# Histogram order swapped in an edge-sorting GNN kernel, and one fill of node rows issued in the next stage

**Trace summary.** One profiled execution on the slowest core, in us unless ns is written; L12 is line 12 of the kernel. 1 busy time (PEld: TensorE's weight loads), 2 busy tenths in 40 slices (PEclk: granted clock), 3 DMA queues, 4 the chain that ended last, 5 costly groups with the idle time before them and its releaser, 6 DMA issues. The chain is left out here.

```text
span 14380.9 us, 86025 instructions
## 1 busy us (share of the span) xinstructions
PE 2558.5 (18%) x17725; PEld 1847.0 (13%) x17725; DVE 6924.8 (48%) x9974; ACT 4726.9 (33%) x5307; POOL 10024.2 (70%) x10181
## 2 busy tenths in 40 slices
PE   7688888600000000100000100000100000000000
PEld 3366666400000000100000100000100000000000
DVE  8677777698444444444444444444444444211112
ACT  7666666576222222222222222222222222111111
POOL 2277777644777776777776777776777776677776
PEclk9977777655555555555555555555555555555555
DMA  8033333486333333333333333333333333111111
GB/s 322 17 111 112 111 111 112 138 323 239 87 94 94 95 97 74 87 96 94 94 95 77 86 96 94 94 94 76 87 94 96 94 94 79 35 42 41 40 40 37
DMA packets 1412762, 1438.93 MB, mean 100 GB/s; under 512 B 1074228, under 2 KB 1158900, under 8 KB 1397988
## 3 DMA queue, kind: packets, MB, share of 16 engines
q1 hardware_dynamic: 1017094, 694.29, 17.8%
q0 software_dynamic: 347104, 503.20, 14.9%
q10 hardware_dynamic: 48510, 240.90, 4.1%
HBM read 925.19 MB, written 512.45 MB: 100 GB/s over the span
## 5 line engine op out<-in xcount | busy, mean ns | idle before, releaser
L1479 POOL DMA_INDIRECT arena<-node_rows,ea x6272 | 5943.1, 948 | 2037.1 <-issue 2002.5
L1566 DVE SCALAR_TENSOR_TENSOR arena<-ea,arena 128x1120 f32<-128x1120 f32 x224 | 299.4, 1337 | 3904.1 <-DMA arena<-node_rows,ea 3904.1
L900 POOL DMA_INDIRECT edge_rows_by_src<-rows_pl,pos_pl x1568 | 1635.9, 1043 | 512.2 <-issue 472.4
L1479 POOL DMA_INDIRECT arena<-source_rows,pair_i x1568 | 1479.5, 944 | 545.9 <-issue 500.0
L1617 DVE TENSOR_TENSOR_SCAN v<-banks,v 128x1421 f32<-128x1421 f32 (+1 forms) x280 | 869.7, 3106 | 1450.3 <-ACT v L1501 1442.6
L1713 PE MATMUL banks<-ident,vc 128*49 128x128 f32 x6 | 2.5, 422 | 8186.1 <-DVE diag L1729 8186.1
L1511 ACT ACTIVATE banks<-d 128x28 f32<-128x28 f32 x224 | 44.5, 198 | 4228.4 <-DVE d L1597 4228.4
L1713 PEld LDWEIGHTS banks<-ident,vc 128*49 128x49 f32 x6 | 0.9, 157 | 8187.7 <-issue 8187.7
L1523 ACT COPY so<-v 128x1372 f32<-128x1372 f32 (+1 forms) x280 | 760.0, 2714 | 181.4 <-DVE v L1617 181.4
L1572 DVE TENSOR_TENSOR_SCAN banks<-banks,qi 128x1392 f32<-128x1392 f32 x224 | 686.7, 3066 | 7.7
L1501 ACT COPY v<-arena 128x1344 f32<-128x1344 f32 x56 | 137.6, 2457 | 1317.1 <-DMA arena<-source_rows,pair_i 1317.1
(11 more groups left out here) (351 smaller groups left out, 12120.3 us busy)
## 6 DMA issues: line engine op xcount, KB each, us to landing
state_rows<-so ACTq DMA_DIRECT2D x336, 700.0 KB, 3.3
arena<-fill_rows SPq DMA_DIRECT2D x280, 672.0 KB, 11.5
ea<-edge_rows_by_src SPq DMA_DIRECT2D x224, 574.0 KB, 5.4
arena<-node_rows,ea POOLq DMA_INDIRECT x6272
er<-edge_rows_by_src SPq DMA_DIRECT2D x37, 2408.0 KB, 9.9
dst_fill_rows<-zeros_cn SPq DMA_DIRECT2D x56, 1134.0 KB
new_d_pl<-dst_fill_rows SPq DMA_DIRECT2D x196, 324.0 KB
arena<-edge_rows_by_src SPq DMA_DIRECT2D x19, 2408.0 KB, 9.8
```

What stands on the lines that cost most here:

```text
L900: nc.gpsimd.indirect_dma_start(out=wide, out_offset=bass.IndirectOffsetOnAxis(ap=pos[q][:, j:j + 1], axis=0), in_=rows[q][:, j, :], in_off ...
L1479: nc.gpsimd.indirect_dma_start(out=out, out_offset=None, in_=src, in_offset=bass.IndirectOffsetOnAxis(ap=idx, axis=0)).then_inc(m["g_lande ...
L1566: nc.vector.scalar_tensor_tensor(gh[:, :, 0:RBF], ea[h][:, :, 0:RBF], 0.1, gh[:, :, 0:RBF], ALU.mult, ALU.add).then_inc(m["rows_used"][h], 1)
```

**Timings so far.**

| quantity | value |
|---|---|
| time, median of 3 runs | 14420.36 us (14415.06 to 14446.65) |
| profiled execution, its own time | 14382.77 us |
| profiled execution, span | 14380.9 us |
| POOL (GpSimd) busy in the span | 10024.2 us (70%) |
| DVE / ACT / PE busy | 6924.8 / 4726.9 / 2558.5 us |
| POOL busy, window 340 to 450 us (second histogram) | 25.36 of 110 us |
| POOL busy, window 450 to 590 us (second histogram) | 0.00 of 140 us |
| POOL busy, window 1000 to 2000 us (scatter stage) | 774.33 of 1000 us |

**Task.**

```python
# N = 6250 nodes, E = 200000 edges (dst sorted), H = 48; one edge list for all layers
ei = emb[atom_z[src]]; ej = emb[atom_z[dst]]
gate = silu(edge_attr @ F1W + F1b) @ F2W + F2b + (ei * (ej @ adapt)).sum(-1, keepdims=True)
msg  = gate * h[dst] * (cw * node_mult[dst])[:, None]
agg  = segment_sum(msg, src, N)                 # h = _ln(h + agg / tot)
for i in range(4):
    score = (Q[src] * K[dst]).sum(-1) + 0.1 * (edge_attr * Q[src][:, :40]).sum(-1) + logm[dst]
    alpha = segment_softmax(score, src)         # written out in the reference
    aggi  = segment_sum(alpha[:, None] * (h[dst] @ Wm[i]), src, N)
    ...                                         # update and layer norm of h
# then one more normalised segment_sum over the same edges, and a layer norm
```

**Change tried.** The histogram by destination is built first and that by source second. The fill of `dst_fill_rows` is issued while the second histogram runs. The fill of `fill_rows` leaves `counts()` and is issued by GpSimd at the head of the scatter stage, ahead of the first scatter; GpSimd waits for its landing at the end of that stage. Its rows, `qn`, are kept in memory until then. The loads of the two index arrays change places.

```diff
@@ counts
+            ORDER = (1, 0)
...
-                    sp.dma_start(src_i[:, :], a["src_cols"][:, :]).then_inc(src_in, 16)
+                    sp.dma_start(dst_i[:, :], a["dst_cols"][:, :]).then_inc(dst_in, 16)
...
@@ counts, GpSimd
-                    pool.wait_ge(firsts, 1)
-                    pool.wait_ge(rows_built, 1)
-                    nc.gpsimd.sem_inc(go, 1)
-                    pool.wait_ge(zero_s, 16 * (T // TC + 2))
-                    nc.gpsimd.sem_inc(go, 1)
-                    for j in range(NB):
-                        nc.gpsimd.indirect_dma_start(
-                            out=fill, out_offset=bass.IndirectOffsetOnAxis(ap=first_i[0][:, j:j + 1], axis=0),
-                            in_=qn[:, j, :], in_offset=None).then_inc(filled, 16)
-
                     pool.wait_ge(table_dma, 32)
                     pool.wait_ge(dst_in, 16)
                     nc.gpsimd.sem_inc(go, 1)
...
-                    pool.wait_ge(firsts, 2)
+                    pool.wait_ge(firsts, 1)
+                    pool.wait_ge(rows_built, 1)
+                    nc.gpsimd.sem_inc(go, 1)
                     pool.wait_ge(zero_d, 16 * (T // TC))
...
-                    pool.wait_ge(filled, 32 * NB)
+                    pool.wait_ge(filled, 16 * NB)
@@ counts, TensorE (ScalarE and VectorE alike)
-                    for key in range(2):
-                        turn(key)
-                        histogram(key)
-                        pe.wait_ge(counted, 2 * key + 1)
+                    for o, key in enumerate(ORDER):
+                        turn(o, key)
+                        histogram(o)
+                        pe.wait_ge(counted, 2 * o + 1)
@@ place, GpSimd
+                    for j in range(NB):
+                        nc.gpsimd.indirect_dma_start(
+                            out=fill, out_offset=bass.IndirectOffsetOnAxis(ap=first_i[0][:, j:j + 1], axis=0),
+                            in_=qn[:, j, :], in_offset=None).then_inc(src_filled, 16)
                     with pool.Fori(0, RLOOPS) as i:
...
+                    pool.wait_ge(src_filled, 16 * NB)
+                    nc.gpsimd.sem_inc(go, 1)
```

More of the change, by code:

```diff
@@ L170, in build @@
         unsorted_i = sb("unsorted_i", [P, 1], I32, held)
+        qn = sb("qn", [P, NB, H], F32, held)
         def counts():
             GB_T = 16
+            ORDER = (1, 0)
             NBLK = T // P
@@ L218, in counts @@
                 eg = s_("eg", [P, NB, 2 * GF])
-                qn = s_("qn", [P, NB, H])
                 drow = s_("drow", [P, NB, DW])
@@ L239, in counts, with groups @@
                 q_v = qnodes.rearrange("(n p) f -> p n f", p=P)
-                def groups(key, emit):
+                def groups(o, emit):
                     def one(i, j):
-                        emit(i, j, j % 2, key * PER_H + (GB_T // 2) * i + j // 2 + 1)
+                        emit(i, j, j % 2, o * PER_H + (GB_T // 2) * i + j // 2 + 1)
                     return one
@@ L267, in _ @@
                     sp.dma_start(w_tmp[:, :], a["edge_weight"][:, :]).then_inc(wt_in, 16)
-                    sp.dma_start(dst_i[:, :], a["dst_cols"][:, :]).then_inc(dst_in, 16)
+                    sp.dma_start(src_i[:, :], a["src_cols"][:, :]).then_inc(src_in, 16)
                     sp.dma_start(prev_i[1:P, :], line[T - 1:T - 1 + last_row].rearrange("(p t) -> p t", t=T)
@@ L343, in _, with turn @@
                                      stop=True).then_inc(emb_ps, 1)
-                    def turn(key):
-                        pe.wait_ge(split, key + 1)
+                    def turn(o, key):
+                        pe.wait_ge(split, o + 1)
                         hold()
@@ L353, in turn, with histogram @@
                                             hi_b[key][:, NBLK * P:T], ident_b[:, :]).then_inc(turned, 1)
-                    def histogram(key):
+                    def histogram(o):
                         def distance(i, j, h, n):
@@ L376, in add @@
                             ins.then_inc(hot[h], 1)
-                        d_, a_ = groups(key, distance), groups(key, add)
+                        d_, a_ = groups(o, distance), groups(o, add)
                         def stretch(i, n):
@@ L385, in stretch @@
                                 a_(i, j)
-                        pe.wait_ge(turned_sb, key + 1)
+                        pe.wait_ge(turned_sb, o + 1)
                         hold()
-                        if key:
-                            pe.wait_ge(counted, 2 * key - 1)
+                        if o:
+                            pe.wait_ge(counted, 2 * o - 1)
                             hold()
@@ L407, in _ @@
                                          stop=True).then_inc(prefix, 1)
-                        if key == 0:
+                        if o == 0:
                             pe.wait_ge(falls_ok, 1)
@@ L417, in _ @@
                     act.dma_start(elems, ee[0:NELEM, :]).then_inc(ee_dma, 16)
-                    for key in range(2):
-                        act.wait_ge(turned, key + 1)
+                    for o in range(2):
+                        act.wait_ge(turned, o + 1)
                         rest = T - NBLK * P
@@ L433, in hi_hot @@
                                                  scale=-1.0).then_inc(hi_in[h], 1)
-                        spans(act, groups(key, hi_hot))
-                        if key == 0:
+                        spans(act, groups(o, hi_hot))
+                        if o == 0:
                             act.wait_ge(wchain, 9)
@@ L439, in _ @@
                                                  scale=-PI / CUT).then_inc(sine, 1)
+                            act.wait_ge(src_in, 16)
                             act.wait_ge(dst_in, 16)
@@ L456, in _, with parts, histogram @@
                         nc.vector.sem_inc(hot[h], 1)
-                    def parts(key, keys):
+                    def parts(o, key, keys):
                         c.link(nc.vector.tensor_single_scalar(part_i[:, :], keys[:, :], 7, ALU.logical_shift_right))
                         nc.vector.tensor_copy(hi_b[key][:, 0:T], part_i[:, :]).then_inc(split, 1)
-                        dve.wait_ge(split, key + 1)
+                        dve.wait_ge(split, o + 1)
                         c.link(nc.vector.tensor_single_scalar(part_i[:, :], keys[:, :], P - 1, ALU.bitwise_and))
                         c.link(nc.vector.tensor_copy(lo_b[key][:, 0:T], part_i[:, :]))
-                    def histogram(key):
+                    def histogram(o, key):
                         def lo_hot(i, j, h, n):
@@ L473, in lo_hot, with bounds @@
                             ).then_inc(lo_in[h], 1)
-                        spans(dve, groups(key, lo_hot))
-                    def bounds(key):
-                        dve.wait_ge(hist, key + 1)
+                        spans(dve, groups(o, lo_hot))
+                    def bounds(o, key):
+                        dve.wait_ge(hist, o + 1)
                         nc.vector.tensor_copy(count[key][:, :], hist_ps[:, 0:NB]).then_inc(counted, 1)
-                        dve.wait_ge(counted, 2 * key + 1)
-                        dve.wait_ge(prefix, key + 1)
+                        dve.wait_ge(counted, 2 * o + 1)
+                        dve.wait_ge(prefix, o + 1)
                         c.link(nc.vector.tensor_copy(tot[:, :], tot_ps[:, 0:NB]))
@@ L502, in bounds @@
                         nc.vector.tensor_copy(first_i[key][:, :], tmp[:, :]).then_inc(firsts, 1)
-                    dve.wait_ge(src_in, 16)
-                    parts(0, src_i)
+                    dve.wait_ge(dst_in, 16)
+                    parts(0, 1, dst_i)
                     dve.wait_ge(node_in, 80)
@@ L511, in _ @@
                     nc.vector.tensor_copy(ee[0:NELEM, GF:2 * GF], misc_ps[0:NELEM, 128:128 + GF]).then_inc(emb_sb, 1)
-                    histogram(0)
+                    histogram(0, 1)
                     dve.wait_ge(ee_rows, 16 * NB)
@@ L519, in _ @@
                     nc.vector.tensor_copy(drow[:, :, 1 + GF:DW], x_n[:, :, :]).then_inc(rows_built, 1)
-                    bounds(0)
-                    dve.wait_ge(dst_in, 16)
-                    parts(1, dst_i)
+                    bounds(0, 1)
+                    dve.wait_ge(src_in, 16)
+                    parts(1, 0, src_i)
                     dve.wait_ge(wt_in, 16)
@@ L545, in _ @@
                     c.link(nc.vector.tensor_scalar(same_d[:, :], same_d[:, :], sorted_f[:, 0:1], None, ALU.mult))
-                    histogram(1)
+                    histogram(1, 0)
                     dve.wait_ge(sine, 1)
@@ L549, in _ @@
                     w.link(nc.vector.tensor_tensor(w_all[:, :], w_all[:, :], w_tmp[:, :], ALU.mult))
-                    bounds(1)
+                    bounds(1, 0)
         def gather_by_dst(mm_):
@@ L832, in place @@
                 sent = [sem(f"sent_s{q}") for q in range(RQ)]
+                src_filled = sem("src_filled")
```

**After the run.** The edit hardly moved the run time (-0.17%).

| | before | after |
|---|---|---|
| time, median of 20 runs | 14420.35 us (14411.9 to 14446.65) | 14393.88 us (14385.21 to 14429.79) |
| ratio after / before, 95% interval | | 0.9983 (0.9976 to 0.9989) |
| profiled execution, its own time | 14382.77 us | 14429.79 us |
| profiled execution, span | 14380.9 us | 14427.9 us |
| scatter stage begins (first VectorE instruction) | 680.22 us | 607.86 us |

What follows compares the result with a forecast made beforehand. GpSimd was taken to bound the kernel, by the exposed destination fill, then by scatter issuing. About 64 us off the path, 62.4 us put back and 17.5 us of wait covered gave 19.3 us less: 14401 us, range 14376 to 14426 us.

Steps and rivals of the forecast that it cites:

- Step 1: Between second histogram and scatter stage: the exposed destination fill can hide beside the second histogram, where GpSimd idled 227.7 us.
- Step 2: Before the scatter stage: about 62 us of fill issuing and perhaps 2 us of landing leave the path; begin about 616 us.
- Step 3: Head of the scatter stage: the source fill stands ahead of the first scatter on GpSimd, the bounding engine; 62 us put back.
- Step 4: Head of the scatter stage: the source fill's 49 issues, about 1.27 us each from start to start, take 62.4 us.
- Step 5: Scatter stage: GpSimd's 17.5 us wait for first rows lies under the fill; first scatter and everything behind move 19 us earlier.
- the feared way to the slower side: Scatter stage's head: 49 source-fill issues each 0.8 us longer add 39 us, about 14440 us; slower by over 0.2%: chance 0.09.

**Why the prediction was right, and which terms of it were off.**

The prediction was 14401 us, 19 us faster, with most of the chance on a difference under 0.2%. Measured were 14393.88 us against 14420.35 us, ratio 0.9983 (0.9976 to 0.9989), so 16 to 35 us faster. The main cause of the outcome: the change takes one GpSimd fill, with its landing and with GpSimd's drain, out of the serial stretch between the second histogram and the scatter stage (72.4 us), and puts the other fill, 65.7 us, at the head of a stage that GpSimd's issuing bounds; there the fill covers only the 17 us in which GpSimd waited for its first rows. The fills themselves nearly cancel: the gain at the first scatter is these 17.5 us and the 10 us of landing and drain that left the path, less some 4 us by which the fill at the head is longer and later. The first scatter moved from 697.73 to 674.15 us, by 23.6 us. The ledger from the two traces:

| term | predicted | shown |
|---|---|---|
| destination fill off the path: the stage begins earlier | 64 us (62 and perhaps 2 of landing) | 72.4 us (680.22 to 607.86) |
| source fill ahead of the first scatter | -62.4 us | -65.7 us (608.46 to 674.15) |
| GpSimd begins 0.6 us after the stage does | none | -0.6 us |
| wait for the first rows, now under the fill | 17.5 us | 17.5 us |
| sum at the first scatter | 19 us | 23.6 us |

- **Step 1, the destination fill can hide beside the second histogram, where GpSimd was idle.** Right. It was issued from 326.1 to 388.9 us, and the histogram's end stayed at 600 us.
- **Step 2, what leaves the path is 62 us of issuing and perhaps 2 us of landing.** The term that was mis-sized, by 8 us. Before, 17.4 us passed from the end of the last issue, 662.8 us, to the next stage: 1.3 us until GpSimd's drain began, with the fill landed, 8.1 us of drain, and 7.9 us of barrier and of clearing semaphores. The last part stayed; the drain, for which the prediction had nothing, went off the path together with the fill, and its 8.1 us are nearly the whole gap between 64 and 72.4 us. With GpSimd made to wait for the landing at the head of the stage the first scatter had a gap of 2.45 us in place of 0.31 us, so waiting for the landing costs 2.1 us; a drain put in by hand behind that wait took another 4.05 us. Such a drain costs time away from the stage's end too, but not always 8.1 us; what sets its length stays open. The trace of before held the answer: its control rows show the drain, while the busy-time views leave such instructions out.
- **Step 3, the source fill is paid in full at the head of the scatter stage, as GpSimd bounds it.** Right. Moving only this fill to the head, with the histograms in their old order, made the kernel 46 us slower (ratio 1.0032, 1.0020 to 1.0045); leaving it out of the changed kernel, which then lacks these rows, gave 0.9947 (0.9931 to 0.9964) of the kernel before, 76 us less, against 24.5 us less with it. Had the stage had slack for it, both would have left the time alone.
- **Step 4, the 62.4 us of that fill.** Short by 3.3 us: 7 of the 49 issues took more than 1 us, up to 1.77 us, where the exposed fill of before had none over 0.98 us. The scatters behind it have such issues too, up to 1.87 us, so this isn't peculiar to the fill; what slows them stays open. This is the feared way to the slower side, slow issues at the head, at a twelfth of the 39 us that it would have cost.
- **Step 5, the head's wait of 17.5 us is covered, and everything behind moves by the same.** The first half is right: waits for VectorE in the stage fell from 39.8 to 1.2 us (the prediction's 37.1 us left out 2.7 us in nine further waits, each no longer than the usual gap). The second held nearly: the last scatter moved by 20.8 us, 2.8 us less than the first, with the scatters at 1045 ns on average in place of 1043 ns.
- **The swap is a means only.** With the histograms swapped and the source fill left exposed at the end of the first stage the kernel took 0.9997 (0.9988 to 1.0007) of the time before; it had 62 us of issuing, the same drain, and its first scatter at 697.06 us.

The two errors, 8 us too little off the path and 4 us too little put back, have opposite signs; the sum was low by 4 to 5 us at the first scatter. That one made good a part of the other is luck. The interval of the ratio is wider than that, so the time alone could not have shown either.

The Trainium skill, Perfetto Trace Analysis, section "DMA Instruction — SWDGE (GPSIMD)", states that the profiled end of such an instruction is the end of descriptor generation, not of the data movement. This case agrees: the 49 issues of the changed kernel's destination fill have a median of 972 ns, and 2.2 us pass from an issue's start to its landing. Reckoning the exposed fill by its issue rows alone therefore leaves out a tail, and here the landing was the smaller part of that tail, the drain the larger.

**What to carry to other kernels.**

Moving a serial piece of GpSimd's work from one exposed place to the head of a stage that GpSimd's own issuing bounds gains, besides what followed it at the old place, only the idle time it then covers, 17 us of 66 here; look for a place where the engine is idle throughout, and not only first in line. When work is taken off the end of a stage, read the whole stretch from its last instruction to the next stage's first one, control rows of each engine included: what follows the work (landing, drain, barrier) may go with it, and it was worth 10 us here beside 62 us of issuing. When a single profiled execution contradicts the median, compare the stages that the change touches: here its passes alone ran 0.6% slower.

**What the runs showed of the hardware that was not expected.**

- A drain of GpSimd behind indirect DMAs can be long even when all their data has landed: 8145 ns at the end of the first stage in all kernels, with 99 or 148 such DMAs ahead of it, and 4049 ns behind a further 49. With none since the drain before it took 34 to 44 ns. At the scatter stage's end in the kernel before it ended 2.7 us after the last of 1,568 scatters was issued, so their number doesn't set it.
- The drains of the other engines at the end of the first stage, 7 ns (SyncE), 228 ns (VectorE), 652 ns (ScalarE) and 1063 ns (TensorE's weight queue), aren't comparable with GpSimd's: in the kernel before those of VectorE, ScalarE and TensorE begin before their engine's last instruction has ended, while GpSimd's begins with its last write landed.
- The mean duration of the same gathers differs between executions: 948 to 951 ns in six of the seven profiled executions and 958 ns in the seventh, over 6,272 gathers. The 64 us between the two ends are more than twice the effect under study.
